# Layer one's segment sum in three bf16 parts instead of fp32 products

**Trace summary.** One profiled execution on the slowest core, in us unless ns is written; L12 is line 12 of the kernel. 1 busy time (PEld: TensorE's weight loads), 2 busy tenths in 40 slices (PEclk: granted clock), 3 DMA queues, 4 the chain that ended last, 5 costly groups with the idle time before them and its releaser, 6 DMA issues. The chain is left out here.

```text
span 2652.2 us, 52591 instructions
## 1 busy us (share of the span) xinstructions
PE 2071.9 (78%) x11734; PEld 1695.6 (64%) x11735; DVE 1734.7 (65%) x3948; ACT 895.2 (34%) x2665; POOL 1726.1 (65%) x1796
## 2 busy tenths in 40 slices
PE   2399998999999999974756787787777778777752
PEld 1288888998999999964435555555555555555532
DVE  3477765454444444456667888878888888788744
ACT  2344444444444444436741222222222222222223
POOL 1477777777777777720027777777777777777713
PEclk9655555555555555556876777777777777777765
DMA  3544444444444444450699656666666666666621
GB/s 86 158 124 127 122 126 122 131 128 130 130 129 129 130 130 128 135 77 2 229 325 275 165 158 154 160 158 155 158 158 161 159 155 159 157 157 157 157 43 51
DMA packets 276405, 377.66 MB, mean 142 GB/s; under 512 B 70962, under 2 KB 213903, under 8 KB 276353
## 3 DMA queue, kind: packets, MB, share of 16 engines
q0 software_dynamic: 84816, 235.59, 33.4%
q1 hardware_dynamic: 187952, 139.66, 19.4%
q10 hardware_dynamic: 3588, 1.84, 0.3%
HBM read 320.87 MB, written 56.04 MB: 142 GB/s over the span
## 5 line engine op out<-in xcount | busy, mean ns | idle before, releaser
L1694 POOL DMA_INDIRECT kv_<-kv,idx_ x912 | 882.6, 968 | 478.4 <-issue 264.9
L1167 POOL DMA_INDIRECT kv<-kv,idx x808 | 789.8, 978 | 272.5 <-issue 235.3
L1283 PE MATMUL psum<-msg,oh 128*128 128x128 f32 x1616 | 621.0, 488 | 36.0 <-issue 34.3
L2029 PE MATMUL psum<-q,oht_ 128*128 x2736 | 366.2, 255 | 215.6 <-DVE prod_ L1874 189.9
L2029 PEld LDWEIGHTS psum<-q,oht_ 128*128 128x128 bf16 x2736 | 266.3, 104 | 342.3 <-issue 281.1
L1283 PEld LDWEIGHTS psum<-msg,oh 128*128 128x128 f32 x1616 | 433.4, 328 | 61.0 <-issue 61.0
L1230 DVE TENSOR_TENSOR prod<-kv,psum 128x512 f32<-128x512 f32 x202 | 138.9, 688 | 462.8 <-DMA kv<-kv,idx 455.2
L1285 PEld LDWEIGHTS psum<-msg,oh 128*128 128x128 f32 x1616 | 438.1, 331 | 0.0
L2060 PE MATMUL psum<-msg_,oh_ 128*48 128x144 f32 x1824 | 346.1, 354 | 15.2 <-issue 11.0
L1285 PE MATMUL psum<-msg,oh 128*128 128x8 f32 x1616 | 349.0, 290 | 0.0
L1273 PE MATMUL psum<-q,oht 128*128 x2424 | 307.2, 301 | 34.2 <-DVE prod L1230 33.0
(11 more groups left out here) (306 smaller groups left out, 2247.4 us busy)
## 6 DMA issues: line engine op xcount, KB each, us to landing
rows_<-key_rows SPq DMA_DIRECT2D x228, 128.0 KB
rows<-local_rows SPq DMA_DIRECT2D x202, 128.0 KB, 3.3
table<-out_ SPq DMA_DIRECT2D x228, 78.8 KB
kv<-qkv SPq DMA_DIRECT2D x25, 660.0 KB
kv_<-kv,idx_ POOLq DMA_INDIRECT x912
kv<-kv,idx POOLq DMA_INDIRECT x808
q_parts<-q_parts SPq DMA_DIRECT2D x25, 480.0 KB
q<-q_parts SPq DMA_DIRECT2D x25, 480.0 KB, 8.1
```

Of the source, the lines that this page charges most:

```text
L1167: pool.indirect_dma_start(kv[:, s, i, :], None, net.kv0, bass.IndirectOffsetOnAxis(ap=idx[:, s, i:i + 1], axis=0))\
L1283: pe.matmul(net.psum[:, cols(blocks[i] * D, D)], oh[:, s, i, :], msg[:, s, i, 0:D], start=False, stop=False, skip_group_check=True)
L1694: pool.indirect_dma_start(kv[:, s, i, :], None, net.kv1, bass.IndirectOffsetOnAxis(ap=idx[:, s, i:i + 1], axis=0))\
L2029: last = pe.matmul(ps[:, i * D:(i + 1) * D], oht[:, o, i * P:(i + 1) * P], q1[:, cols(groups[i] * (3 * D) + part * D, D)], start=(part == ...
```

**Timings so far.**

| | before |
|---|---|
| median of 3 runs | 2664.17 us (2661.31 to 2665.94) |
| profiled execution | 2653.85 us, span 2652.2 us |
| TensorE busy, whole span | 2071.9 us (78%) |
| VectorE busy, whole span | 1734.7 us (65%) |
| GpSimd busy, whole span | 1726.1 us (65%) |
| layer one's gathers, first to last start | 114.0 to 1151.9 us |
| mean granted TensorE clock | 0.646 |

**Task.**

```python
score = jnp.einsum('ehd,ehd->eh', K[src], Q[dst]) / np.sqrt(DH)
score = jnp.exp(jnp.clip(score, -5.0, 5.0))
m = V[src] * score[:, :, None]
wV = jax.ops.segment_sum(m, dst, num_segments=n)      # 128 columns
z = jax.ops.segment_sum(score, dst, num_segments=n)   # 8 heads
```

**Patch.** The one-hot `oh` becomes bf16. A message tile (fp32) is split on VectorE: `upper` reads the upper two bytes of each fp32 as a bf16, `rest` is the message less that part, and `least` is `rest` less its own upper part. That is two more VectorE operations per step, over four tiles of 136 columns each. TensorE sums each tile with six bf16 products (three of 128 columns, three of 8) in place of two fp32 ones, and waits for `parted` in place of `msg_ready`.

```diff
+def upper(ap):
+    halves = ap.bitcast(BF16)
+    return halves[:, 1::2] if len(halves.shape) == 2 else halves[:, :, 1::2]
...
-        oh = sb("oh", [P, RING, G, P], F32)
+        oh = sb("oh", [P, RING, G, P], BF16)
...
+        rest = sb("rest0", [P, 2, G, D + H], F32)
+        least = sb("least0", [P, 2, G, D + H], BF16)
+        rest_ready, parted = sems(nc, "m0", "rest_ready", "parted")
...
                                   spread(msg[:, s, :, D:D + H].unsqueeze(3), [P, G, H, DH]), ALU.mult)\
                     .then_inc(msg_ready, 1)
+                dve.wait_ge(msg_ready, m + 1)
+                if there(m - 2):
+                    dve.wait_ge(added, m - 1)
+                dve.tensor_tensor(rest[:, s % 2, :, :], msg[:, s, :, :], upper(msg[:, s, :, :]), ALU.subtract)\
+                    .then_inc(rest_ready, 1)
+                dve.wait_ge(rest_ready, m + 1)
+                dve.tensor_tensor(least[:, s % 2, :, :], rest[:, s % 2, :, :], upper(rest[:, s % 2, :, :]),
+                                  ALU.subtract).then_inc(parted, 1)
...
-                pe.wait_ge(msg_ready, m + 1)
+                pe.wait_ge(parted, m + 1)
                 for i in range(G):
-                    pe.matmul(net.psum[:, cols(blocks[i] * D, D)], oh[:, s, i, :], msg[:, s, i, 0:D],
-                              start=False, stop=False, skip_group_check=True)
-                    last = pe.matmul(net.psum[:, cols(blocks[i] * H + Z, H)], oh[:, s, i, :], msg[:, s, i, D:D + H],
-                                     start=False, stop=False, skip_group_check=True)
+                    parts = upper(msg[:, s, i, :]), upper(rest[:, s % 2, i, :]), least[:, s % 2, i, :]
+                    for part in parts:
+                        pe.matmul(net.psum[:, cols(blocks[i] * D, D)], oh[:, s, i, :], part[:, 0:D],
+                                  start=False, stop=False, skip_group_check=True)
+                    for part in parts:
+                        last = pe.matmul(net.psum[:, cols(blocks[i] * H + Z, H)], oh[:, s, i, :], part[:, D:D + H],
+                                         start=False, stop=False, skip_group_check=True)
```

**After the run.** Change in run time: +1.2%.

The changed kernel takes 2692.28 us (median, 2684.2 to 2697.72) against 2662.74 us of the kernel before, 29.5 us more; the ratio is 1.0115, with a 95% interval of 1.0077 to 1.0154. It is slower, and by more than the forecast.

What follows compares the result with a forecast made beforehand. GpSimd's gathers were taken to bound layer one's loop, with TensorE's saving worth nothing. VectorE delays of 5 to 10 us over some 50 steps, plus a microsecond at the drain, gave 2670 us, 8 times in 10 between 2657 and 2686.

Steps and rivals of the forecast that it cites:

- GpSimd is the bound, TensorE's saving is worth nothing: Layer one's edge loop: GpSimd's gathers are tighter than TensorE, whose steps shorten by 0.2 us or more, worth nothing.
- Nothing in the change touches the gathers: GpSimd in layer one's loop: gathers stay at 1.27 us each, 5.1 us per step of four, with no real wait.
- 3.8 us still fits into 5.0: VectorE late in the loop: 2.4 us per step plus 1.4 us for the split still fits.
- The loss in the first 72 steps for want of VectorE time: VectorE, also sorting, reaches 5.1 us per step against GpSimd's 5.13; late messages hold gathers back, 5 to 10 us.
- The strongest way to the other side: Shorter TensorE work ends the gathers' few waits (8.5 of 500 us): about 2654 us; any faster result had 0.14.

**Why the forecast of a loss was right and its size and reason wrong.**

The forecast was 2670 us, 8 times in 10 between 2657 and 2686; the kernel took 2692.28 us, 29.5 us more than the kernel before.

**Main cause.** The change makes the gathers longer. GpSimd sets the pace of layer one's loop, with 808 gathers one behind the other. A gather that starts 0.05 us or more into one of the two subtractions that the split adds on VectorE is held until that subtraction ends, and then takes 0.82 us more, against 0.95 us for a whole free gather. The subtractions, `rest` and `least`, read two SBUF inputs each and run right behind the messages, which read two as well. In the profiles of before and after, the gathers' busy time went from 789.8 to 820.6 us, 30.8 us, and the span grew by 30.0 us. With both subtractions replaced by one-input copies of about the same length, at the same places and with the same waits and products (nothing is subtracted then), the kernel took 2642.39 us, 14.6 us less than its own series of the kernel before, and from 500 to 1100 us the mean gather took 946 ns instead of 1022.

The gathers' busy time goes with the medians through all variants, in the same order and within 6 us. The busy time is that of the profiled run less the 789.8 us of the profiled kernel before; each median is taken against its own series of the kernel before:

| kernel | gathers' busy time, minus before (us) | median, minus before (us) |
|---|---|---|
| the change | +30.8 | +29.5 |
| split, with the fp32 products of before | +37.2 | +36.1 |
| six products without the split | +4.1 | -1.4 |
| split with one-input operations | -12.8 | -14.6 |
| split with two inputs in the first operation only | -9.0 | -11.9 |
| the same two operations in exchanged order | +4.4 | +1.8 |

**GpSimd is the bound, TensorE's saving is worth nothing: right.** TensorE's busy time per step fell from 4.81 us (570.85 us in 118.75 steps) to 3.45 us (390.34 us in 113.25), more than the 0.2 us that was forecast as the least, and with the six products and no split the ratio to the kernel before was 0.9993.

**"Nothing in the change touches the gathers": the step that failed.** I took 1.27 us per gather, 0.97 us of it busy, as given, since the gathers hardly waited for a semaphore. They still hardly do: their idle time is 275.1 us against 272.5. But the duration of a gather hung on what VectorE did meanwhile, and the sum had no term for that; it measured 30.8 us. The trace of before showed it: the median gather took 946 ns and the mean was 978, and 51 of 490 between 505 and 1125 us were long.

**"3.8 us still fits into 5.0" late in the loop: true of the time, false as a conclusion.** This was VectorE's time per step with the split, against GpSimd's. It measured 3.87 us (437.94 us in 113.25 steps), and with one-input operations of 720 ns each in place of the subtractions the gathers run at 946 ns. Yet the loss arose there: the last 520 gathers were busy 500.1 us before and 530.3 us now, and from the first of them to the last it took 660.4 us before and 693.6 us now.

**The loss in the first 72 steps for want of VectorE time, 5 to 10 us: did not happen.** In these steps, where VectorE also sorts for layer two, the 288 gathers were busy 289.7 us before and 290.3 us now, and from the first of them to the first behind them it took 377.5 and 378.0 us, though VectorE was now busy 339.87 of 370 us. The new holds took the place of old ones: from 120 to 490 us the messages and the sorting's operations had made most of 42 gathers long (17.3 us of excess over 0.946), and now 82 are long, 63 of them held by `least`, with 17.8 us of excess. That these two sums are nearly equal is luck of where the operations lie. So the direction of the forecast was right by luck, through a mechanism that the runs refute.

**The strongest way to the other side, about 2654 us by fewer waits:** the 2642.39 us with one-input copies show that there was room below the kernel before, but in held gathers and not in waits for semaphores. Shorter TensorE work by itself did not open it (ratio 0.9993).

The Trainium skill's page "SBUF — State Buffer", section "Who interferes with whom", says that a VectorE instruction with two SBUF inputs contends with a GpSimd instruction that reads SBUF, because the second input comes through a shared read interface. The trace agrees for the gathers, whose indices lie in SBUF: the 73 that start while `least` is subtracted take 1.08 to 1.25 us, against 0.95 us for a free one. The same section infers that such a two-tensor operation leaves a DMA from GpSimd alone, since making descriptors needs the write interface; here the measurement differs, and decides: a gather that starts while `rest` runs takes up to 1.50 us.

Open: what in a gather needs VectorE to be done, and why 0.82 us are left after that; no run separates the parts of a gather. Open too is what makes an operation hold one. Two tensors in SBUF are not the whole condition: the one-hot `oht`, with one fp16 tensor and one number per partition, held 20 gathers between 505 and 1125 us of the kernel before, each ending about 0.82 us behind it. It takes 346 ns for 512 elements where the reduction of the scores takes 686; whether its speed or its second, one-column input matters, no run shows. The kind of instruction alone does not decide either: `prod`, the `tensor_tensor` that multiplies gathered K by expanded Q, with one input in SBUF and one in PSUM, held none of the 30 gathers that, in all seven kernels from 505 to 1125 us, started at least 0.06 us into it and 0.15 us ahead of its end.

**What to carry to other kernels.**

Where gathers issued by GpSimd set the pace, price VectorE work not by its length alone but by whether its kind of operation holds a gather (here operations on two SBUF tensors and the one-hot did, reductions and `prod`, with one input in PSUM, did not) and by whether it runs as a gather starts. Compare the median of a gather with its mean before taking its time as given: a spread with no semaphore behind it is a cost that another engine can raise or lower. Here the order of two operations alone, one with two inputs and one with one, was worth some 14 us (2645.06 and 2660.22 us, 11.9 us below and 1.8 us above the kernel before of their own series).

**What the runs showed of the hardware that I had not expected.**

- All 118 held gathers of the changed kernel from 505 to 1125 us started while the operation that held them was already running. In the run with a two-input `rest` in the first place, `rest` started 0.12 us behind a gather's start and left it at 0.95 us. In the changed kernel `rest` had to have begun about 0.05 us before: 21 gathers that started up to 0.042 us behind the start of `rest` took 0.942 to 0.948 us, and the 44 that started 0.052 us or more behind it took 1.29 to 1.50 us. An operation that ended 0.25 us behind a gather's start (`rest` 564.37 to 565.09, gather at 564.84, in exchanged order) made it 1.07 us.
- A reduction, with its one input in SBUF, did not hold a gather, though it runs about as long as the subtraction (686 and 720 ns): the 116 gathers of the changed kernel that start between 505 and 1125 us while the scores are reduced take 0.942 to 0.955 us, the 65 that start while `rest` is subtracted 1.27 us in the mean, and the 73 with `least` 1.14 us.
- Taking every second 16-bit half of fp32 data as the moving operand (the columns that stream through TensorE) cost TensorE nothing that the profile shows: the 128-column products on `rest` (halves) and on `least` (packed bf16) both took 307 ns in the mean over the whole changed kernel (248.3 and 248.5 us for 808).
